# Turning the attention probabilities by DMA transposes instead of by TensorE and ScalarE

**Profile.** One profiled execution on the slowest core, in us unless ns is written; L12 is line 12 of the kernel. 1 busy time (PEld: TensorE's weight loads), 2 busy tenths in 40 slices (PEclk: granted clock), 3 DMA queues, 4 the chain that ended last, 5 costly groups with the idle time before them and its releaser, 6 DMA issues.

```text
span 3121.0 us, 64132 instructions; the slowest of 8 cores (3117.5 to 3121.0 us)
## 1 busy us (share of the span) xinstructions
PE 3064.6 (98%) x21648; PEld 1673.5 (54%) x21648; DVE 1808.8 (58%) x4169; ACT 1544.1 (49%) x3034; POOL 61.8 (2%) x120
## 2 busy tenths in 40 slices
PE   7899999999999999999999999999999999999999
PEld 4655555555555555555555555555444444444444
DVE  2777777777777777777777777787411111111111
ACT  0056777767777777767777776777400000000000
POOL 2000000000000000000000000000000000000000
PEclk8999999999999999999999999999999999999999
DMA  9811111111111111111111111127343443443441
GB/s 156 143 27 30 37 37 37 35 25 37 36 37 35 37 25 35 37 37 37 31 29 35 37 38 35 23 45 255 85 112 100 112 113 100 110 115 98 112 115 68
DMA packets 72604, 206.63 MB, mean 66 GB/s; under 512 B 8288, under 2 KB 24288, under 8 KB 61408
## 3 DMA queue, kind: packets, MB, share of 16 engines
q0 software_dynamic: 16704, 102.87, 18.9%
q1 hardware_dynamic: 55584, 99.65, 9.2%
HBM read 255.55 MB, written 49.81 MB: 98 GB/s over the span
## 4 chain that ended last, share of the span: by engine, by line
PE 94%; ACT 2%; DMA 1%; issue 1%; DVE 1%; POOL 0%; ACTq 0%; DVEq 0%; POOLq 0%
PE pp L373 42%; PE pp L508 28%; PE p_pt L462 8%; PE p_o L481 7%; PE ps L448 7%; DMA wg<-Wblk 1%; PE pp L495 1%; ACT ptt L590 1%; PE pg L335 1%; ACT pr L603 1%; PE prt L336 0%; PE pv L388 0%; DVE negm L901 0%; PE p_rep L350 0%; DVE outst L923 0%
## 5 line engine op out<-in xcount | busy, mean ns | idle before, releaser
L373 PE MATMUL pp<-xn,wg 128*128 128x512 bf16 x6016 | 1536.4, 380 | 2.1 <-DVE qraw L691 2.1
L901 DVE TENSOR_REDUCE negm<-ps 128x1 f32<-128x1024 f32 (+7 forms) x768 | 701.7, 914 | 243.8 <-PE ps L448 189.1
L590 ACT COPY ptt<-p_pt 128x1024 bf16<-128x1024 bf16 (+7 forms) x768 | 585.9, 763 | 449.0 <-PE p_pt L462 445.6
L373 PEld LDWEIGHTS pp<-xn,wg 128*128 128x128 bf16 x6016 | 528.9, 98 | 382.8 <-issue 8.8
L508 PE MATMUL pp<-xn,wg 128*128 128x512 bf16 x2816 | 631.1, 379 | 0.6 <-ACT xn L618 0.4
L923 DVE TENSOR_TENSOR outst<-pp,ost 128x512 f32<-128x512 f32 x128 | 88.5, 692 | 703.2 <-PE pp L508 703.2
L603 ACT ACTIVATE pr<-ps,negm 128x1024 bf16<-128x1024 f32 (+7 forms) x512 | 479.6, 937 | 7.4 <-DVE negm L901 7.0
L637 ACT ACTIVATE ost<-pp 128x512 bf16<-128x512 f32 x120 | 71.6, 597 | 800.1 <-PE pp L495 800.1
L508 PEld LDWEIGHTS pp<-xn,wg 128*128 128x128 bf16 x2816 | 266.9, 98 | 321.8 <-issue 19.6
L462 PEld LDWEIGHTS p_pt<-const_sb,pr 128*128 128x128 bf16 x4352 | 302.0, 98 | 180.6 <-issue 20.1
L462 PE MATMUL p_pt<-const_sb,pr 128*128 128x128 bf16 x4352 | 368.3, 219 | 13.9 <-ACT ptt L590 8.5
(11 more groups left out here) (94 smaller groups left out, 1412.1 us busy)
## 6 DMA issues: line engine op xcount, KB each, us to landing
wg<-Wblk POOLq DMA_DIRECT2D x47, 1024.0 KB, 8.6
xs<-xT SPq DMA_DIRECT2D x128, 256.0 KB, 4.0
outT<-outst SPq DMA_DIRECT2D x128, 256.0 KB, 2.9
wg<-Wo_blk POOLq DMA_DIRECT2D x22, 1024.0 KB, 10.1
xn<-xC POOLq DMA_DIRECT2D x32, 512.0 KB, 66.9
OTs<-ost SPq DMA_DIRECT2D x124, 128.0 KB, 1.7
xn<-OTs SPq DMA_DIRECT2D x4, 3968.0 KB, 14.5
wgx<-Wo_blk POOLq DMA_DIRECT2D x10, 1024.0 KB, 10.2
```

Source lines behind the costliest of these rows:

```text
L373: mm = t.matmul(p_pr[p % 2][:], weights(o)[:, hb * 128:(hb + 1) * 128], xn[c][:, hb * TC:(hb + 1) * TC], start=(hb == 0), stop=(hb == NHB ...
L590: a.copy(ptt[s % NPT][:, 0:n], p_pt[:, 0:n]).then_inc(s_teva, 1)
L901: v.tensor_reduce(negm[:, k:k + 1], p_s[s % 2][:, 0:nb * 128], AX.X, ALU.max, negate=True).then_inc(s_max, 1)
```

**Timings so far.**

| what | value |
|---|---|
| median of 3 runs | 3121.83 us |
| span of the profiled execution (slowest core) | 3121.0 us |
| spans of the 8 cores | 3117.5 to 3121.0 us |
| granted TensorE clock, mean of each core | 0.996 to 0.997 |
| busy, whole span: PE / DVE / ACT | 98% / 58% / 49% |
| busy in the 700 us from 1100 to 1800: PE / DVE / ACT | 700.00 / 528.19 / 495.54 us |
| share of the DMA engines in that stretch | 0.16 |
| chain that ended last, by engine | PE 94%, ACT 2%, DMA 1%, DVE 1%, issue 1% |
| chain, by line | L373 42%, L508 28%, L462 8%, L481 7%, L448 7% |

**Task.**

```python
# per core: x is 2048 x 4096; 32 query heads, 8 key/value heads, head size 128
xn = layernorm(x)
q, k, v = rope(xn @ Wq.T), rope(xn @ Wk.T), xn @ Wv.T
scores = q @ k.T / sqrt(128)             # causal mask
attn = softmax(scores)                   # rows: queries, columns: keys
s = (attn @ v) @ Wo.T
g = silu(lora_experts(xn))               # 4 experts of rank 16, the best 2 of them
out = x + s * g
```

**Change tried.** Each chunk of scaled probabilities is turned by one DMA transpose from SBUF to SBUF, issued from SyncE's queue; TensorE's transposes, the PSUM tile that they filled and ScalarE's copies of it are gone. The turning is issued 3 steps behind the scores (before: 4), the products with V come 7 steps behind (before: 5). There are 7 buffers of probabilities (6) and 5 of turned ones (3). The stretch of 64 packed steps takes 41 slots (43). SyncE's program now follows the slots, with the stores of the attention output and the input and output tiles of the last phase put between the transposes. The scratch of the software DMA rings is set to 8192.

```diff
-T_LAG = 4
-PV_LAG = 5
-NP = 6
-NPT = 3
+T_LAG = 3
+PV_LAG = 7
+NP = 7
+NPT = 5
-FAST, SLOW = 680, 744
+FAST, SLOW, SLOW_SLOTS = 680, 744, 41
...
-    nc = bass.Bass("TRN2", target_bir_lowering=False)
+    nc = bass.Bass("TRN2", target_bir_lowering=False, dynamic_dma_scratch_size=8192)
...
+    d_t = [sem(f"d_t{i}") for i in range(NPT)]
...
-    def pe_transpose(t, s):
-        h, i, b, nb, end = CHUNKS[s]
-        t.wait_ge(s_scale, s + 1)
...
-        for k in range(nb):
-            mm = t.transpose(p_pt[:, k * 128:(k + 1) * 128], pr[s % NP][:, k * 128:(k + 1) * 128], ident)
-        mm.then_inc(s_t, 1)
+    def wait_transposed(e, s):
+        e.wait_ge(d_t[s % NPT], 16 * (s // NPT + 1))
 
     def pe_values(t, s):
         h, i, b, nb, end = CHUNKS[s]
         g, j, r = h // 4, i // 4, i % 4
-        if on_scalar(s):
-            t.wait_ge(s_teva, TEVA_CNT[s])
-        else:
-            t.wait_ge(s_tevd, TEVD_CNT[s])
+        wait_transposed(t, s)
...
-                if 0 <= s - T_LAG < NCHK:
-                    pe_transpose(t, s - T_LAG)
...
-    def act_evict_transposed(a, s):
-        n = CHUNKS[s][3] * 128
-        a.wait_ge(s_t, s + 1)
-        if s >= NPT:
-            a.wait_ge(s_pv, s - NPT + 1)
-        a.copy(ptt[s % NPT][:, 0:n], p_pt[:, 0:n]).then_inc(s_teva, 1)
...
         if s >= NP:
-            a.wait_ge(s_t, s - NP + 1)
+            wait_transposed(a, s - NP)
...
+    def sp_transpose(y, s):
+        nb = CHUNKS[s][3]
+        y.wait_ge(s_scale, s + 1)
+        if s >= NPT:
+            y.wait_ge(s_pv, s - NPT + 1)
+        y.dma_start_transpose(bass.AP(ptt[s % NPT], 0, [[1024, 128], [128, nb], [1, 128]]),
+                              pr[s % NP][:, 0:nb * 128]).then_inc(d_t[s % NPT], 16)
...
+        for sl in range(4 * START, END_SLOT + 2):
+            for s in STEPS.get(sl, []):
+                if 0 <= s - T_LAG < NCHK:
+                    sp_transpose(y, s - T_LAG)
+                u = UNIT_AT.get(s - PV_LAG - 1, 4 * NQH)
+                if u < 4 * (NQH - 1):
+                    sp_store_o(y, u)
...
+            if sl - 1 in OUT_AT:
+                sp_output(y, OUT_AT[sl - 1])
```

More of the change, by code:

```diff
@@ L77, in slot_of @@
     if s < SLOW:
-        return FIRST_SLOT + FAST + ((s - FAST) * 43 + 63) // 64
-    return FIRST_SLOT + FAST + 43 + s - SLOW
+        return FIRST_SLOT + FAST + ((s - FAST) * SLOW_SLOTS + 63) // 64
+    return FIRST_SLOT + FAST + SLOW_SLOTS + s - SLOW
 STEPS = {}
-for _s in range(NCHK + 8):
+for _s in range(NCHK + PV_LAG + 2):
     STEPS.setdefault(slot_of(_s), []).append(_s)
@@ L87 @@
     LAST_CHUNK[(_h, _i // 4)] = _s
+UNIT_AT = {LAST_CHUNK[x]: u for u, x in enumerate(UNITS)}
 OEV_AT = {LAST_CHUNK[x] + PV_LAG: u for u, x in enumerate(UNITS)}
@@ L105 @@
 assert max(STEPS) < min(x for x, t in DELTA_AT.items() if t >= NTAIL)
-def on_scalar(s):
-    return True
 MAX_CNT, MIN_CNT, EA_CNT, CMB_CNT = [], [], [], []
-TEVD_CNT, TEVA_CNT = [], []
-_mx = _mn = _ea = _cm = _td = _ta = 0
+_mx = _mn = _ea = _cm = 0
 for _s, (_h, _i, _b, _n, _e) in enumerate(CHUNKS):
@@ L122 @@
         _cm += 1 + _b
-    if on_scalar(_s):
-        _ta += 1
-    else:
-        _td += 1
     MAX_CNT.append(_mx)
@@ L130 @@
     CMB_CNT.append(_cm)
-    TEVD_CNT.append(_td)
-    TEVA_CNT.append(_ta)
 ROPE_CNT, VT_CNT = [], []
@@ L244, in psums @@
             return [ps.enter_context(nc.psum_tensor(n, s, d)) for n, s, d in shapes]
-    pp0, pp1, ps0, ps1, p_pt, p_o = psums(
+    pp0, pp1, ps0, ps1, _spare, p_o = psums(
         ("pp0", [128, TC], F32), ("pp1", [128, TC], F32), ("ps0", [128, 1024], F32), ("ps1", [128, 1024], F32),
-        ("p_pt", [128, 1024], BF16), ("p_o", [128, TC], F32))
+        ("spare", [128, TC], F32), ("p_o", [128, TC], F32))
     p_pr, p_s = [pp0, pp1], [ps0, ps1]
@@ L279, in build_nc @@
         sem(n) for n in ("s_proj", "s_pev", "s_rot", "s_rope", "s_vt", "s_vev"))
-    s_qk, s_mask, s_max, s_min, s_exp, s_ea, s_sum2, s_rec, s_scale, s_t, s_tevd, s_teva, s_pv, s_oev = (
-        sem(n) for n in ("s_qk", "s_mask", "s_max", "s_min", "s_exp", "s_ea", "s_sum2", "s_rec", "s_scale", "s_t", "s_tevd",
-                         "s_teva", "s_pv", "s_oev"))
+    s_qk, s_mask, s_max, s_min, s_exp, s_ea, s_sum2, s_rec, s_scale, s_pv, s_oev = (
+        sem(n) for n in ("s_qk", "s_mask", "s_max", "s_min", "s_exp", "s_ea", "s_sum2", "s_rec", "s_scale", "s_pv", "s_oev"))
     s_st, s_dl, s_sig, s_gate, s_mul, s_out = (
@@ L646, in act_program @@
             for s in STEPS.get(sl, []):
-                if 0 <= s - T_LAG < NCHK and on_scalar(s - T_LAG):
-                    act_evict_transposed(a, s - T_LAG)
                 if 0 <= s - 1 < NCHK:
@@ L861, in dve_start @@
                 dve_mid(v, c)
[L863 to L868, removed]
     def dve_scale(v, s):
@@ L938, in dve_program @@
             for n, s in enumerate(steps):
-                if 0 <= s - T_LAG < NCHK and not on_scalar(s - T_LAG):
-                    dve_evict_transposed(v, s - T_LAG)
                 if 0 <= s - SCALE_LAG < NCHK and CHUNKS[s - SCALE_LAG][4]:
@@ L1011, in sp_load_xs, with sp_output @@
         y.dma_start(xs[k % 2][:], bass.AP(xT, nb * 128 * S + c * TC, [[S, 128], [1, TC]])).then_inc(d_xt[k % 2], 16)
+    def sp_output(y, k):
+        nb, c = TILES[k]
+        y.wait_ge(s_out, k + 1)
+        y.dma_start(bass.AP(outT, nb * 128 * S + c * TC, [[S, 128], [1, TC]]), outst[k % 2][:]).then_inc(d_out[k % 2], 16)
+        if k + 2 < NT:
+            sp_load_xs(y, k + 2)
     def sp_program(y):
@@ L1015, in sp_program @@
         y.dma_start(tri[:], bass.AP(cf_in, 8, [[32, 128], [1, 16]])).then_inc(d_tri, 16)
[L1016 to L1029, removed]
+        for sl in range(4 * START, END_SLOT + 2):
[5 more added lines that the diff above has]
+                    sp_store_o(y, u)
+                    if u == 4 * (NQH - 3):
+                        y.wait_ge(s_pv, 96 * 7)
+                        sp_load_xs(y, 0)
+                        sp_load_xs(y, 1)
+                    if u >= 4 * (NQH - 2):
+                        sp_load_o(y, u - 4 * (NQH - 2))
+            if sl - 1 in OUT_AT:
+                sp_output(y, OUT_AT[sl - 1])
         y.wait_ge(d_out[0], 16 * NT // 2)
```

**Forecast.** Attention was taken to be bound by TensorE, busy for all 700 us from 1100 to 1800. Sum: 3122 - 245 (transposes) - 14 (idling) + 45 (VectorE and DMA waits) = 2908 us, range 2868 to 3350.

**Outcome.** Change in run time: -4.4%.

The changed kernel takes 2987.86 us, the median of 4 runs (2977.62 to 3298.56), beside 3122.4 us of the kernel before. The ratio is 0.9559, interval [0.9528, 0.9590]: 4.4% faster, about 138 us. In some executions, one of these four among them, the cores of one die run at a lower granted clock and take longer; ratios and comparisons of cores leave such cores out.

A forecast was written before the change was run, and what follows sets the result against it.

The forecast's parts named there:

- removing the transposes is worth 245 us, and 14 us of waits go with them: TensorE in attention: 4352 transposes at 0.056 us each save 245 us, and 14 us of idling ahead of them goes.
- VectorE, at some 85% of the shorter step, takes back 20 to 40 us: Attention steps shrinking from 2.7 to about 2.4 us: VectorE holds back the widest chunks and packed steps, costing 20 to 40 us.
- the transposes fill about 430 us of the DMA engines' time: DMA engines in attention: 143 MB of transposes at the plain queue's rate fill about 430 us of some 1,700 us.
- the sum's rate: DMA transposes in attention move at the plain queue's rate, 5.77 MB in 2.5% of 16 x 700 us.
- the rival: DMA transposes in attention: 557,000 packets of 256 bytes at 44 ns need 1530 us; slower overall had chance 0.32.
- a few waits behind weight loads cost 10 us: DMA transposes in attention have over 9 us to land; a few waits behind 8.4 us weight loads cost 10 us.
- the term for DMA: Transposes landing late behind weight loads in attention: 10 us added to the kernel's time.
- the way to the other side: Attention's 256-byte rows at 44 ns nearly fill it; at twice that the kernel ends near 4,200 us; slower had chance 0.32.

**Why the forecast fell short in size, though not in direction.**

The main cause of the outcome is that 4352 transposes left TensorE's stream, in which one of them, for a block of 128 keys, cost 0.056 us. Without any turning the kernel took 2914.6 us, 208 us less than before; with the rest of the change alone (deeper buffers, longer lag, tighter packing) it took 3126.9 us, no less than the 3122 us before. DMA transposes then gave back 70 of the 208 us, 50 of them in one short stretch at the end of attention, where they share the DMA engines with four large loads. The forecast was a gain of 214 us and the measured one is 138.

- **Step: removing the transposes is worth 245 us, and 14 us of waits go with them.** The price of a block held: with no turning and with VectorE's divisions cut short, the first 680 of the 768 steps shrank by 214.8 us, as their 3844 blocks at 0.056 us say (215). The rest did not come whole. The last 32 steps did not give their share of 11 us: from step 736 to the end that run took 1005.6 us on core 0, against 1002.6 us in the kernel before (means of the eight cores: 1000.4 and 1001.6). And of the 14 us that TensorE idled ahead of its transposes on the slowest core, 12 lay between 2000 and 2200 us, in the packed steps and the last ones, where it idles for other reasons too; the packed steps from 680 to 736 shrank by 19.8 us, 2 more than their 314 blocks are worth. So of 259 us 230 were to be had (ratio 0.9264).
- **Step: VectorE, at some 85% of the shorter step, takes back 20 to 40 us.** It held, at the lower end. VectorE was busy 83% of the steady stretch in the changed kernel, and cutting its divisions to one block took 22 us off the kernel without turning (0.9335 to 0.9264).
- **Step: the transposes fill about 430 us of the DMA engines' time, as they move at the plain queue's rate.** It missed by two. The page has 38.9% of 16 x 2979.1 us for the hardware queue after, and 9.2% of 16 x 3121.0 us before (`q1 hardware_dynamic: 55584, 99.65, 9.2%`): 13,948 us more, 872 us of all 16 engines, for 143 MB. That is 164 GB/s, half the 330 GB/s of the plain queue. The rows of 256 bytes took 24 ns of an engine each, where the sum's rate amounts to 12 ns and the rival took 44 ns. The Trainium skill (Advanced Engine Details and Errata, X-Bar Transpose) says that these transposes are as fast as regular DMAs, at 350 to 400 GB/s; the measured 164 GB/s decides here.
- **Step: a few waits behind weight loads cost 10 us, and nothing else holds a transpose up.** The second half of this is where the forecast failed: the term for DMA measured 70 us (0.9335 to 0.9559). The waits that it named were priced about right. On core 0 an 8-block transpose landed in 3.3 us (median of 226) when no weight load was under way and in 6.5 us (90th percentile 9.6) when one was (74 of them); with four steps of 2.4 us to land in, most of that stays hidden. Up to step 736 TensorE waited for turned probabilities 10.5 us in all on core 0 and 16.3 us on the slowest core, and each of these waits was for a transpose that landed 8.6 to 11.6 us after its issue with a weight load under way. The larger part, 50 us, came from transfers that the sum never listed: four loads of the attention output, 3968 KB each, at the end of attention, which were off TensorE's path before. They already kept the DMA engines 81% busy over the 24 steps from 736 to 760, which took 66 us; the transposes of those steps had to share them, the one behind each load landed 14 to 17 us after its issue on the slowest core, and the 24 steps took 109 us. With the loads cut to 1 head of 31 they took 67 us and the kernel 2937 us (ratio 0.9400); with 16 heads 90 us and 2956 us. So it is the bytes of the loads beside the transposes that cost the time. With the loads issued from another queue the 24 steps still took 92 to 110 us, with the engines 98% busy, so order within one queue does not explain the stop. What share it has stays open: the other queue saved a net 7 us on the mean of four cores, but it cut the waits for probabilities by some 15 us and brought a new wait of 9 to 15 us for output weights behind the loads. Some 8 us of the 46 (109.3 against 63.6 without turning, core 0) are TensorE's clock, which was granted at 0.80 on average in that stretch while TensorE stood idle between products.
- **Step: the way to the other side, where a row costs 44 ns of an engine (attention nearly filled) or twice that (4,200 us).** It did not come: 24 ns a row left the engines 64 to 69% busy in the steady part.

The sum as measured is 3122 - 259 + 29 (what the last steps and the idle time ahead of the transposes did not give) + 22 (VectorE) + 70 (DMA) = 2984 us, which the ratio of 0.9559 gives too. The forecast of 2908 us had 3122 - 259 + 45, where 45 is the 10 us of DMA waits and 35 us of VectorE, out of its 20 to 40. So 60 of the 76 us between the two are the DMA term and 29 the gain that did not come whole, and 13 us too much for VectorE hid part of it.

What stays open: how much of the stop at the four loads is the order within SyncE's queue, as the run with another queue had a new wait of its own; and why the waits for probabilities in that run differ so much between cores (17.2 to 32.5 us).

**What to carry to other kernels.**

Work moved from an engine to the DMA engines must be weighed against their load in each stretch, not on average: list every large transfer that was harmless because nothing waited on it, as it now delays what the bottleneck waits for. Price a DMA transpose by its 256-byte rows (24 ns of an engine each here) and not by a plain copy's rate. And once the bottleneck's step is cut by a tenth, the engine at 75% before is the next to be counted.

**What the runs showed of the hardware.**

- The issue of a transpose holds SyncE's queue 1.13 us for 1 block of 128x128 and 1.23 us for 8; landing took 2.3 us from issue for 1 block and 3.3 us for 8 (medians on the slowest core). A block more costs 0.14 us between these two. Chunks of 7 blocks, half of which met a weight load, have a median of 6.6 us. All 768 rows of the slowest core:

```profile
L956 SPq DMA_TRANSPOSE ptt<-pr x768: 1119/1232/13370, 171.4 to 2068.7; - x192
...
DMA to landing us min/median/max: 2.2/3.2/17.2
```

- The Trainium skill (VectorE: DVE Perf Modes, The three transpose paths) gives 1309 ns for a 128x128 block by DMA against 390 ns on TensorE. In these runs the latency is longer (2.3 us), but a block cost only 0.14 us more inside a large transpose, and on TensorE, back to back, 0.056 us.
- With the DMA engines 64 to 69% busy all through attention (49% for the queue of the transposes, between 1100 and 1800 us), VectorE's and ScalarE's instructions kept their durations: the maximum 913 ns on average (914 before), the exponential 927 ns (937 before).
